# Attention's P times V as one float32 product with V stationary, in a fused attention and feed-forward kernel

**Profiler page.** The page is one execution under the profiler, slowest core; times in us unless marked ns, Lnnn a source line. Parts: engine busy times, 40 slices in busy tenths (PEclk is TensorE's granted clock), DMA queues, the critical chain, the costliest instruction groups (busy, mean ns, idle before and its releaser), DMA issues. The chain is left out here.

```text
span 180.4 us, 3953 instructions
## 1 busy us (share of the span) xinstructions
PE 119.3 (66%) x1114; PEld 78.2 (43%) x1114; DVE 156.2 (87%) x299; ACT 107.0 (59%) x196; POOL 111.8 (62%) x152
## 2 busy tenths in 40 slices
PE   0452779897978879786967947576264765566162
PEld 0120538664746658464655525152142433333141
DVE  0159779899998998999979799989999999999971
ACT  3230147786777857686895774656639757757221
POOL 2952057787582957848377379854964966967900
PEclk9999987999999999999998795769969969969758
DMA  4978871944634225365307020000000000000002
GB/s 144 313 240 256 251 210 47 283 135 122 191 122 151 85 87 178 118 190 191 135 3 233 6 116 2 0 4 0 2 0 29 0 29 29 0 31 29 0 29 62
DMA packets 17374, 18.28 MB, mean 101 GB/s; under 512 B 1472, under 2 KB 13264, under 8 KB 17360
## 3 DMA queue, kind: packets, MB, share of 16 engines
q1 hardware_dynamic: 17360, 18.11, 32.0%
HBM read 13.31 MB, written 4.73 MB: 100 GB/s over the span
## 5 line engine op out<-in xcount | busy, mean ns | idle before, releaser
L1059 POOL TENSOR_TENSOR probs_low<-probs 128x512 f16<-128x512 f32 (+1 forms) x56 | 59.6, 1092 | 29.3 <-ACT probs L669 29.3
L669 ACT ACTIVATE probs<-psum,lift 128x512 f32<-128x512 f32 x64 | 42.3, 681 | 11.7 <-PE psum L451 11.3
L808 DVE TENSOR_REDUCE neg_max<-psum 128x2 f32<-128x512 f32 x64 | 41.8, 681 | 5.2 <-PE psum L435 5.1
L435 PE MATMUL psum<-stack 96*128 96x256 bf16 x128 | 26.4, 294 | 10.2 <-DVE neg_max L808 5.8
L685 ACT ACTIVATE zv<-psum 128x512 bf16<-128x512 f32 (+1 forms) x30 | 15.3, 511 | 23.5 <-PE psum L415 10.3
L451 PE MATMUL psum<-stack 99*128 99x256 bf16 x128 | 26.0, 286 | 1.9 <-ACT probs L669 1.6
L471 PE MATMUL psum<-zv,probs 128*128 128x64 bf16 x256 | 24.6, 198 | 2.8 <-POOL probs_low L1059 2.4
L1115 POOL TENSOR_TENSOR acts_g<-act,gain 128x1024 f32<-128x1024 f32 x8 | 18.8, 2351 | 10.8 <-DVE act L963 10.8
L471 PE MATMUL psum<-zv,probs_low 128*128 128x64 bf16 x256 | 24.4, 197 | 0.0
L471 PEld LDWEIGHTS psum<-zv,probs 128*128 128x128 bf16 x256 | 20.5, 101 | 5.3 <-POOL probs_low L1059 3.0
L629 PE MATMUL psum<-w_int,y_int_t 128*128 128x256 bf16 x64 | 11.7, 345 | 11.7 <-ACT y_int_t L770 11.7
(11 more groups left out here) (75 smaller groups left out, 236.7 us busy)
## 6 DMA issues: line engine op xcount, KB each, us to landing
stack<-image SPq DMA_DIRECT2D x32, 192.0 KB, 2.9
image<-zv SPq DMA_DIRECT2D x16, 128.0 KB, 2.4
image<-zv SPq DMA_DIRECT2D x8, 192.0 KB, 2.5
w_raw<-wg_t SPq DMA_DIRECT2D x2, 512.0 KB, 5.4
x_t<-x SPq DMA_DIRECT2D x8, 128.0 KB, 3.3
w_raw<-wu_t SPq DMA_DIRECT2D x2, 512.0 KB, 4.8
w_raw<-wd_t SPq DMA_DIRECT2D x2, 512.0 KB, 4.0
out<-out_sb SPq DMA_DIRECT2D x8, 128.0 KB, 1.7
```

The costliest lines, as they stand in the source:

```text
L435: mm = pe.matmul(SC[h % 2][:, q * T:(q + 1) * T], two[0:KZ, STAT, h % HH, q * P:(q + 1) * P], two[0:KZ, MOV, h % HH, :], start=True, stop= ...
L669: act_e.activation(probs[:, h, :, :].rearrange("p k q -> p (k q)"), LG[h % 2], ACT.Exp, scale=SCALE, bias=lift[:, :]).then_inc(probs_done, 1)
L808: dve.tensor_reduce(neg_max[:, h, :], SC[h % 2].rearrange("p (q k) -> p q k", q=TT), AX_X, ALU.max, negate=True).then_inc(max_done, 1)
L1059: pool.tensor_tensor(probs_low[:, h, 0:end, :], probs[:, h, 0:end, :], probs_high[:, h, 0:end, :], ALU.subtract).then_inc(low_done, 1)
```

**Timings so far.**

| | before |
|---|---|
| median of 3 runs (lowest to highest) | 183.72 us (182.66 to 183.99) |
| the profiled execution: time, span | 182.16 us, 180.4 us |
| TensorE busy, VectorE, ScalarE, GpSimd | 119.3, 156.2, 107.0, 111.8 us |
| VectorE, row maxima (L808) | 41.8 us, 64 of 681 ns |
| VectorE, quantising weights (L868, L870, L872) | 5.0, 5.5, 4.7 us, three of each |
| VectorE, probs_low (L833), ctx_sum (L842) | 11.7, 8.3 us |
| GpSimd, probs_low (L1059) | 59.6 us |
| ScalarE, exponentials (L669) | 42.3 us, 64 of 681 ns |

**Task.**

```python
# attention, for each of 8 batches: x is (128, 256), 8 heads, dk = 16
q = xt @ Wq.T
scores = scale * einsum('bhqd,bhkd->bhqk', qh, qh)     # q, k and v are all qh
logits = (scores * cmask + (1.0 - cmask) * NEG) * rmask
attn = softmax(logits, axis=-1)
ctx = einsum('bhqk,bhkd->bhqd', attn, qh)
out = ctx @ Wo.T
# feed-forward, three linear layers with quantised weights, H = 256, I = 1024
weight_quant(w): scale = 1 / mean(|w|); clip(round(w * scale), -1, 1) / scale
activation_quant(x): scale = 127 / max(|x|, row); clip(round(x * scale), -128, 127) / scale
activated = up * square(relu(gate))
result = x + bit_linear(subln(activated), w_down)
```

**Patch.** P times V becomes two float32 products for each head, one for each half of the keys. V (128 x 32: sixteen columns of V, sixteen of ones) is stationary and the head's exponentials (256 columns) move; the result has heads on the partitions, in groups of 32, in a single bank. ScalarE copies it (`copy_pv`), TensorE turns it with four float32 transposes (`turn_pv`), and VectorE normalises a batch at once. `probs_low`, `ctx_sum` and the exponential's bias go away. V is kept in float32, written by ScalarE from a projection of its own (`take_v`). The three weights are quantised on GpSimd, the sums of the second and third in steps 3 and 5. The loops of all engines are written out, and x for the projection of V comes from `x_all` and is not loaded a second time.

```diff
             def times_v(b, h):
-                g = h // HH
...
-                for q in range(TT):
-                    for k in range(TT):
-                        for n, part in enumerate((probs_high, probs_low)):
-                            mm = pe.matmul(PV[g][:, q * HH + h % HH, :], part[:, h, k, q * P:(q + 1) * P], v_cols[b.p][:, :, k, h, :],
-                                           start=(k == 0 and n == 0), stop=(k == TT - 1 and n == 1))
-                mm.then_inc(pv_done, 1)
+                g, j = h // HH, h % HH
+                pe.wait_ge(probs_done, HEADS * b + h + 1)
...
+                for k in range(TT):
+                    mm = pe.matmul(PV[j * VW:(j + 1) * VW, g * T:(g + 1) * T], v_sb[b % 2][:, k, h, :],
+                                   probs[:, h, k, :], start=(k == 0), stop=(k == TT - 1))
+                mm.then_inc(pv_done, 1)
+
+            def turn_pv(b):
+                pe.wait_ge(pv_copied, b + 1)
...
                 for q in range(TT):
+                    for g in range(2):
+                        at = (q * 2 + g) * P
+                        mm = pe.transpose(CQ[:, at:at + P], pv_sb[:, g, q * P:(q + 1) * P], ident[:, :])
+                mm.then_inc(cq_done, 1)
...
-            def invert_sums(b, g):
-            def add_parts(b, g):
-            def normalise(b, g):
+            def normalise(b):
+                dve.wait_ge(cq_done, b + 1)
...
+                dve.reciprocal(inv_sum[:, :], turned[:, :, DK]).then_inc(inv_done, 1)
...
+                dve.tensor_tensor(ctx_sb[:, :, :], turned[:, :, 0:DK],
+                                  inv_sum[:, :].unsqueeze(2).to_broadcast([P, TT * HEADS, DK]), ALU.mult).then_inc(ctx_done, 1)
...
-            with pool.Fori(0, B) as t:
-                for h in range(POOL_HEADS):
-                    low_part(Batch(t, 0, 0), h)
-
-            pool.wait_ge(w_scale_done, 3)
+            for w in range(3):
+                ternary(w)
```

More of the change, by code:

```diff
@@ L14 @@
 import math
-from collections import namedtuple
 from contextlib import ExitStack
@@ L71, in adaln_ffn @@
     LAG = 3
-    assert D == P and KZ == 96 and T == 256 and B % 2 == 0
+    assert D == P and KZ == 96 and T == 256 and B == 8 and HH * VW == P
     image = nc.dram_tensor("image", (B, SLOTS + 1, DK, HEADS, T), BF16, kind="Internal").ap()
@@ L108, in adaln_ffn @@
         consts = sb("consts", [P, 2])
-        lift = sb("lift", [P, 1])
-        zv = [sb(f"zv{p}", [P, 4, 2 * T], BF16) for p in range(2)]
-        x_t = [sb(f"x_t{p}", [P, T]) for p in range(2)]
+        zt = [sb(f"zt{p}", [P, 3, T], BF16) for p in range(2)]
+        v_sb = [sb(f"v_sb{p}", [P, TT, HEADS, VW]) for p in range(2)]
         stack = [sb(f"stack{p}", [P, 2, 2, HH, T], BF16) for p in range(2)]
@@ L119, in adaln_ffn @@
         probs = sb("probs", [P, HEADS, TT, T])
-        probs_low = sb("probs_low", [P, HEADS, TT, T], F16)
-        ctx_sum = sb("ctx_sum", [P, 2, TT * HH, DK])
-        inv_sum = sb("inv_sum", [P, 2, TT * HH])
+        pv_sb = sb("pv_sb", [P, 2, T])
+        inv_sum = sb("inv_sum", [P, TT * HEADS])
         ctx_sb = sb("ctx_sb", [P, TT * HEADS, DK])
@@ L143, in adaln_ffn @@
         LG = [psum[:, 2, :], psum[:, 3, :]]
-        PV = [psum[:, 4 + g, 0:TT * HH * VW].rearrange("p (n w) -> p n w", w=VW) for g in range(2)]
+        PV = psum[:, 4, :]
+        CQ = psum[:, 5, :]
         ZP = psum[:, 6, 0:T]
-        AO = ZP
         VP = psum[:, 6, T:2 * T]
-        ZV = psum[:, 6, :]
         MT = psum[0:2 * HH, 7, 0:T // 2].bitcast(BF16)
         CT = psum[:, 7, T:2 * T]
[L151 to L157, removed]
+        WS = psum[:, 5, 0:3]
+        turned = CQ.rearrange("p (n w) -> p n w", w=VW)
+        v_cols = [v_sb[p][:, :, :, 0:DK].rearrange("p k h d -> p (k h) d") for p in range(2)]
         GT = [psum[:, 0, :], psum[:, 1, :]]
@@ L254, in adaln_ffn, with col @@
         out_scale = sb("out_scale", [P, 2])
[L256 to L262, removed]
+        def col(b, c):
+            return tok[b % 2][:, c:c + 1]
         block = ctx.enter_context(nc.Block())
@@ L282, in load_stack @@
[L282 to L292, removed]
+                sp.wait_ge(part_done[2], b + 1)
@@ new lines, in store_parts, with load_stack @@
+                slots = image[b].rearrange("s d h t -> (d h) s t")
+                parts = zt[b % 2]
+                sp.dma_start(slots[:, 1:6:2, :], parts[:, 0:3, :]).then_inc(z_stored[b % 2], DMA)
+                sp.dma_start(slots[:, 0:3:2, :], parts[:, 0:2, :]).then_inc(z_stored[b % 2], DMA)
+                sp.dma_start(slots[:, 4:7:2, :], parts[:, 0:1, :].to_broadcast([P, 2, T])).then_inc(z_stored[b % 2], DMA)
+            def load_stack(b, g):
+                sp.wait_ge(z_stored[b % 2], STORES * DMA * (b // 2 + 1))
+                if b >= 2:
+                    sp.wait_ge(logits_done, HEADS * (b - 2) + (g + 1) * HH)
+                rows = image[b, :, :, g * HH:(g + 1) * HH, :].rearrange("s d h t -> (s d) (h t)")
@@ L349, in place_max @@
             def place_max(b, c):
[L351 to L369, removed]
@@ L372, in _ @@
[L372 to L378, removed]
@@ L379, in _ @@
-            step(None, batch(0, B - 1), None, None)
-            sp.dma_start(gain[:, :], subln.rearrange("(o i) -> o i", o=1).to_broadcast([P, I])).then_inc(gain_in, DMA)
[L382 to L390, removed]
+                sp.wait_ge(mrow_done, 2 * b + c + 1)
@@ new lines, in place_max @@
+                sp.dma_start(stack[b % 2][KZ + 1:KL, c, MOV, :, :], max_row[c][:, :]).then_inc(mrow_in[c], DMA)
+            late_weights = {1: (1, wu_t, 0), 2: (1, wu_t, 1), 3: (2, wd_t, 0), 4: (2, wd_t, 1)}
+            for s in range(B + 1):
+                if s >= 1:
+                    place_max(s - 1, 1)
+                if 1 <= s < B:
+                    load_mask_row(s)
+                    if s + 1 < B:
+                        load_stack(s + 1, 0)
+                if s in late_weights:
+                    load_weight(*late_weights[s])
+                if s < B:
+                    place_max(s, 0)
+                if 1 <= s < B - 1:
+                    load_stack(s + 1, 1)
+                if s + 2 < B:
+                    store_parts(s + 2)
@@ L391, in _ @@
+            sp.dma_start(gain[:, :], subln.rearrange("(o i) -> o i", o=1).to_broadcast([P, I])).then_inc(gain_in, DMA)
+            for b in range(B):
+                sp.wait_ge(final_done, b + 1)
+                sp.dma_start(out[b], out_sb[b % 2][:, :]).then_inc(stored[b % 2], DMA)
             for p in range(2):
@@ L427, in scores @@
                 if h % HH == 0:
-                    pe.wait_ge(stack_in[b.p][h // HH], 2 * DMA * (b.half + 1))
-                if h >= 2 or not (isinstance(b.t, int) and b.t == 0):
-                    pe.wait_ge(max_done, HEADS * b.t + h - 1)
-                two = stack[b.p][:, h // HH, :, :, :]
+                    pe.wait_ge(stack_in[b % 2][h // HH], 2 * DMA * (b // 2 + 1))
+                if HEADS * b + h >= 2:
+                    pe.wait_ge(max_done, HEADS * b + h - 1)
+                two = stack[b % 2][:, h // HH, :, :, :]
                 for q in range(TT):
@@ L440, in logits @@
                 if h == 0:
-                    pe.wait_ge(mask_row_in[b.p], 2 * DMA * (b.half + 1))
+                    pe.wait_ge(mask_row_in[b % 2], 2 * DMA * (b // 2 + 1))
                 if h % HH == 0:
-                    pe.wait_ge(mrow_in[h // HH], DMA * (b.t + 1))
-                if h >= 2 or not (isinstance(b.t, int) and b.t == 0):
-                    pe.wait_ge(probs_done, HEADS * b.t + h - 1)
-                two = stack[b.p][:, h // HH, :, :, :]
+                    pe.wait_ge(mrow_in[h // HH], DMA * (b + 1))
+                if HEADS * b + h >= 2:
+                    pe.wait_ge(probs_done, HEADS * b + h - 1)
+                two = stack[b % 2][:, h // HH, :, :, :]
                 for k in range(TT):
@@ L501, in turn_ctx, with out_proj, step @@
                 mm.then_inc(ct_done, 1)
[L503 to L510 removed]
+            def out_proj(b):
+                pe.wait_ge(ctx_t_done, b + 1)
+                pe.matmul(attn_out(b), wo[:, :], ctx_t[:, :], start=True, stop=True).then_inc(ao_done, 1)
             def sum_up(w):
                 pe.wait_ge(w_summed, w + 1)
[L515 to L517 removed]
                 pe.matmul(WS[:, w:w + 1], ones[:, :], w_sums[:, w:w + 1], start=True, stop=True).then_inc(w_total, 1)
[L520 removed]
+            def step(s):
+                b = s if s < B else None
+                prev = s - 1 if s >= 1 else None
+                old = s - 2 if s >= 2 else None
+                far = s + 2 if s + 2 < B else None
                 for h in range(HEADS):
@@ L556, in _ @@
             pe.wait_ge(minus_ident_done, 1)
-            for far in (batch(0, 0), batch(0, 1)):
+            for far in (0, 1):
                 project(far, None)
-                subtract_part(far, None, 0)
-                subtract_part(far, None, 1)
+                subtract_part(far, 0)
```

(242 more changed lines are left out.)

439 lines of the change are left out of this document (167 added, 272 removed).

**After the run.** New time over old: 1.129, so slower.

The kernel after takes 208.07 us (median of ten runs, 206.75 to 210.02), the kernel before beside it 184.25 us (182.40 to 185.11). The ratio is 1.129, with a 95% interval of 1.123 to 1.135: slower by 13%, about 24 us. The forecast was 191.2 us with a range up to 199 us. The profiled execution of after took 209.59 us, its span is 207.7 us.

A forecast was written before the change was run, and what follows sets the result against it. VectorE bound the attention stage before and TensorE would bind it after: 183.7 us + 17.5 (seven batches) - 10 (closing step -6.5, start -1.5, feed-forward and leftover heads -2) = 191.2 us, range 185.5 to 199.

The forecast's parts named there:

- A float32 product over 256 columns takes 0.43 us, 0.86 us a head: P times V in the attention stage: two float32 products a head on TensorE, 0.86 us, where a head took 0.23 us.
- 13.4 us a batch: Attention stage after the change: time for each of the six batches behind the second; TensorE's items were summed to 13.2 us.
- The seven batches were forecast at +17.5 us: Second to last attention batch: 73.5 us before, about 91 us after, with TensorE binding.
- VectorE's relief at about 3 us a batch: Attention stage: dropping probs_low and ctx_sum takes about 3 us a batch off VectorE.
- The second batch takes 10.5 us, as before: Attention stage: the second batch was put at about 10.5 us, the figure given for each of seven batches before.
- off the path: The weights' three quantisations, put on GpSimd, were claimed to lie off the path; no separate size given.
- The closing step takes 12.5 to 13.5 us, -6.5 us: From 98.3 us to the first act at 118.1 us: two 5 us quantisations leave VectorE, TensorE alone needs 12.5 to 13.5.
- An earlier start, -1.5 us: Start of the kernel: beginning earlier was claimed to give back 1.5 us.
- The feed-forward rounds, -2 us: Feed-forward stage: rounds without register work, together with leftover heads, were claimed to give back 2 us.
- The way to the other side that the forecast named: Closing step, start and feed-forward give back 12 us, TensorE adds 8 as gaps hide products: 180 us; faster by over 1%: 0.09.

**Why the prediction was wrong.**

The forecast was slower, 191.2 us; the kernel took 208.07 us. The direction was right, and so was the mechanism, that TensorE becomes the engine that binds; the sizes of several terms were not. In the profiled executions the spans differ by 27.3 us where the forecast's terms add up to 7.5 us. Of the 19.8 us between, 12.0 us are in the seven batches, 4.8 us in the closing step, 2.4 us in the feed-forward stage and 0.6 us in the start.

**The main cause.** In the new form each head's P times V streams 256 float32 columns twice through TensorE, alone, for about 1.07 us, where the eight 16-bit products before took 0.23 us. Over 64 heads that is 64 x 0.84, about 54 us, more on TensorE, which makes it the engine that binds in the attention stage (9.51 of 10 us busy, where VectorE had 9.46 before). With nothing changed but P and V in bfloat16 the kernel took 176.11 us, 32 us less and 8 us under before: the float32 products cost more than the whole 24 us that the change slows the kernel by. With two heads issued one behind the other it took 184.06 us: 24 us of the loss come from issuing one head at a time, with a stationary operand of 32 columns among operands of 128, so that nothing runs beside it.

**"A float32 product over 256 columns takes 0.43 us, 0.86 us a head": mis-sized, the larger miss.** The 0.43 us was read from a product with a stationary operand of 128 columns; the new one has 32. The trace of after shows 0.98 us for a head and 0.09 us of gap ahead of it. With V set among zeros in an operand of 128 columns, the same 256 columns moving, a head took 0.87 us without a gap, and the kernel 198.51 us. The difference of 0.21 us, times eight heads, is 1.7 us a batch; the forecast had 13.4 us a batch and TensorE's output products lie 15.07 us apart in after (53.74 and 68.81 us), and 13.49 us apart with the wide operand (51.35 and 64.84 us). The seven batches were forecast at +17.5 us and measured at +29.5 us; with the wide operand they took 93.8 instead of 103.0 us, so the narrow operand accounts for 9.2 of the 12.0 us. (The forecast's own items add up to 13.2 us a batch; it went on with 13.4 us and gave no reason. It also put VectorE's relief at about 3 us a batch, where the 11.7 and 8.3 us over eight batches make 2.5 us; no term hangs on that.) The forecast named the number of columns that move and passed over the shape of the operand that stands still. On the number of columns the Trainium skill, "FP8 and Floating Point Precision", section "TensorE Precision Notes", says that true float32 takes four passes through the array; the traces agree, with 0.43 us for 256 float32 columns beside 0.11 us for 256 bfloat16 ones.

**"The second batch takes 10.5 us, as before", and the quantisations on GpSimd are "off the path": mis-sized, and in part wrong.** The second batch took 13.7 us. This is the rest of the miss in the seven batches: with the wide operand it took 13.2 us (23.92 to 37.13 us), and the six behind it 13.4 us each, as forecast. The 10.5 us were the mean of seven; the second batch itself took 8.8 us before. Three of the new heads now stand ahead of its last scores (at 32.22, 33.87 and 35.39 us), and while GpSimd quantised the first weight, VectorE was held and TensorE waited 1.62 us for it, where it waited 0.35 us before. How the 4.9 us divide between the two was not tested by a run.

**"The closing step takes 12.5 to 13.5 us, -6.5 us": wrong.** It took 18.0 us, against 19.7 us before. TensorE's own closing step is indeed 12.4 us, from the transposed maxima at 129.37 us to the transposed x at 141.75 us. But the stretch it was set against runs from the last row maximum to the first act, and holds 2.4 us of the step before it and 3.2 us of the last three heads, the first gate product and its activations behind it. Two stretches with different ends were compared. The two quantisations did leave VectorE; what took their place at the end of the step was TensorE again: with bfloat16 products the same stretch took 11.2 us.

**"An earlier start, -1.5 us": -0.9 us.** VectorE was free at 13.3 us, but the first scores wait for the stack to land, and the first row maximum started at 17.33 us instead of 18.25 us.

**"The feed-forward rounds, -2 us": nothing.** From the first act to the end it is 62.3 us before and 62.8 us after, and 61.6 to 62.5 us in the three experiments. The register work left VectorE's queue, but a round still takes some 7 us: the starts of y_round lie 6.9 us apart after (173.64 and 180.58 us) and 6.9 us before (147.45 and 154.32 us). VectorE's own work fills the rounds in both: it is busy 14.88 of 15 us before (145 to 160 us) and 14.79 of 15 us after (165 to 180 us). That term had no row behind it.

**The way to the other side that the forecast named** (8 us more on TensorE, 12 us given back, 180 us) supposed that product time hides in TensorE's gaps. The gaps before were 1.9 us in 10; the heads alone brought 0.84 us each. They could not hold it, and what came back was 2.2 us, not 12.

**What to carry to other kernels.**

Price a product by all of its shape: type, moving columns, and the width of the stationary operand beside that of its neighbours in the order. Here a narrow operand among wide ones cost 0.2 us a head, in a gap and in slower passes, and two heads of the same narrow products, issued one behind the other into different groups of 32 partitions, took the time of one. With single heads the swap lost 24 us; with pairs it came out level with before. When an engine off the path becomes the bound, price its whole period, and compare stretches that begin and end at the same marks.

**What the hardware showed that was not expected.**

Products overtake each other. In after, the transposition of the maxima (a stationary operand of 8 columns, its result in the first group of 32 partitions) is issued behind all four passes of a head whose result lies in the second group, and starts between the first and the second of them. This stands in six batches of the trace, one of them:

```profile
62.74 0.40 PE L366 MATMUL psum<-probs,v_sb 128*32 128x256 f32 x1
62.76 0.28 PE L386 MATMUL psum<-ident_b,max_part 128*8 128x128 bf16 x2
62.98 0.81 PE L366 MATMUL psum<-probs,v_sb 128*32 128x256 f32 x3
```

A tiny VectorE instruction can be held for as long as a GpSimd instruction runs. With P and V in bfloat16, VectorE's copy of 8 columns, which takes 0.18 us in most batches, took 1.49 us and ended at 58.77 us, when GpSimd's quantising instruction had ended at 58.74 us. VectorE's row, GpSimd's row, and TensorE's row behind them:

```profile
57.28 1.49 DVE L674 CAST max_part<-neg_max 128x8 bf16<-128x8 f32 x1
```
```profile
56.76 1.98 POOL L829 TENSOR_SCALAR w_raw<-w_raw,w_scale 128x2048 f32<-128x2048 f32 x1 [26.52 <-DVE w_scale L695]
```
```profile
59.05 0.37 PE L386 MATMUL psum<-ident_b,max_part 128*8 128x128 bf16 x2 [1.08 <-DVE max_part L678]
```

The Trainium skill, "SBUF — State Buffer", section "Who interferes with whom", describes a port pair that VectorE and GpSimd share as an exclusive lock: whoever issues first has it for the whole instruction. These rows agree. TensorE idled 1.08 us for the copy, and its clock then fell to 0.50 of full speed, the 1.2 GHz level, for the next 6 us. Busy us and granted clock by stretches of 2 us:

```profile
58.00:60.00 2.00, 0.95 (x6) 0.52 (x6) 1.54 (x3) 0.39 (x1) 1.92 (x2) 0.76 0.96 302
60.00:62.00 2.00, 2.00 (x9) 0.69 (x8) 0.76 (x2) 1.34 (x3) 1.92 (x2) 0.50 0.23 70
62.00:64.00 2.00, 2.00 (x9) 0.69 (x7) 1.19 (x2) 0.72 (x3) 0.71 (x1) 0.50 0.03 8
64.00:66.00 2.00, 2.00 (x8) 1.74 (x9) 0.51 (x3) 0.59 (x2) 0.00 (x0) 0.53 0.01 2
```

The kernel with pairs has the same held copy (59.07 us, 1.49 us long), a wait of 1.67 us on TensorE and a clock of 0.61 and 0.54 in the 4 us from 62 us on. In after the copy at 68.46 us was held as long, TensorE waited 0.72 us and kept its full clock. But a long wait alone doesn't bring the low clock: when the third weight was quantised, the same two kernels had a wait of 1.23 us (bfloat16, ended at 83.92 us) and of 1.67 us (pairs, ended at 87.00 us), and the clock was 1.00 in every 2 us from 82 to 92 us and from 84 to 94 us. Why it fell in the one case and not in the other stays open.

The first weight meets the second batch. In after, VectorE's subtraction of 8 columns, 0.20 us long before, took 1.92 us beside GpSimd's quantising instruction, and TensorE waited 1.62 us. After's three rows, then before's:

```profile
24.57 1.98 POOL L829 TENSOR_SCALAR w_raw<-w_raw,w_scale 128x2048 f32<-128x2048 f32 x1
24.66 1.92 DVE L678 TENSOR_TENSOR max_part<-neg_max,max_part 128x8 bf16<-128x8 f32 x1
26.68 0.37 PE L386 MATMUL psum<-ident_b,max_part 128*8 128x128 bf16 x2 [1.62 <-issue]
...
25.12 0.20 DVE L827 TENSOR_TENSOR max_part<-neg_max,max_part 128x8 bf16<-128x8 f32 x1
```

So moving the quantisation to GpSimd is not quite free: with bfloat16 products, the batch that holds the second weight's took 13.8 us (output products at 57.27 and 71.06 us) and the one ahead of it 11.1 us (46.20 to 57.27 us). No run here took the quantisation off GpSimd, so that the held instructions cause this is argued from the rows, not shown by a run.
